# A vision tower's attention by images in array quarters, v placed by DMA, and the experts' up product with w1 stationary

**Profile.** The page is one execution under the profiler, slowest core; times in us unless marked ns, Lnnn a source line. Parts: engine busy times, 40 slices in busy tenths (PEclk is TensorE's granted clock), DMA queues, the critical chain, the costliest instruction groups (busy, mean ns, idle before and its releaser), DMA issues.

```text
span 317.7 us, 6896 instructions
## 1 busy us (share of the span) xinstructions
PE 275.2 (87%) x2086; PEld 241.0 (76%) x2087; DVE 202.8 (64%) x579; ACT 164.1 (52%) x595; POOL 62.4 (20%) x105
## 2 busy tenths in 40 slices
PE   7949999799899799899799897957469999999981
PEld 7928888598688588789588785737359999988871
DVE  2986778828887838887838888045346665655630
ACT  3453687955396964486973489220025344344220
POOL 2640001003001003001003000020512335335221
PEclk9977999699999899999899999885999999999997
DMA  7999200004000003100001009765210221221100
GB/s 256 276 359 428 124 2 2 0 2 140 30 0 0 0 0 109 58 0 0 0 0 56 0 2 387 308 234 221 70 53 12 63 74 43 62 67 36 34 0 0
DMA packets 5583, 27.87 MB, mean 88 GB/s; under 512 B 1431, under 2 KB 2723, under 8 KB 4926
## 3 DMA queue, kind: packets, MB, share of 16 engines
q1 hardware_dynamic: 3486, 17.32, 15.4%
q10 hardware_dynamic: 288, 6.29, 4.8%
q0 software_dynamic: 1792, 4.04, 4.5%
HBM read 24.99 MB, written 3.34 MB: 89 GB/s over the span
## 4 chain that ended last, share of the span: by engine, by line
PE 58%; DVE 19%; ACT 8%; issue 7%; POOL 3%; DMA 1%; DVEq 1%; POOLq 0%
PE psum L415 17%; PE psum L650 11%; PE psum L473 8%; ACT late L744 4%; PE psum L400 4%; PE psum L464 3%; PE psum L638 3%; PE psum L452 3%; PE psum L443 2%; DVE late L931 2%; POOL rstd L1202 2%; PE psum L510 2%; DVE top L902 2%; DVE late L897 2%; PE psum L534 1%
## 5 line engine op out<-in xcount | busy, mean ns | idle before, releaser
L744 ACT ACTIVATE late<-late,top 108x108 f32<-108x108 f32 (+1 forms) x144 | 52.6, 373 | 2.8 <-DVE top L903 2.8
L415 PE MATMUL psum<-xn_hi,wq_parts 128*128 128x288 f32 x144 | 37.2, 326 | 2.8 <-DVE xnB_lo L875 1.9
L1199 POOL TENSOR_SCALAR veps<-mv 96x1 f32<-96x1 f32 x24 | 5.6, 235 | 170.9 <-DVE mv L857 170.3
L650 PE MATMUL psum<-w2s,kT 128*128 x192 | 34.8, 331 | 2.4 <-DVE kT L1123 1.3
L650 PEld LDWEIGHTS psum<-w2s,kT 128*128 128x128 f32 x192 | 30.8, 190 | 4.5 <-issue 4.3
L473 PE MATMUL psum<-wo,oT 128*96 128x192 f32 x144 | 31.2, 373 | 1.1 <-ACT oT L773 1.1
L415 PEld LDWEIGHTS psum<-xn_hi,wq_parts 128*128 128x128 f32 x144 | 25.5, 197 | 5.6 <-issue 2.2
L452 PE MATMUL psum<-ident,late 108*108 108x108 f32 (+1 forms) x144 | 19.5, 260 | 10.9 <-DVE late L911 10.9
L473 PEld LDWEIGHTS psum<-wo,oT 128*96 128x96 f32 x144 | 26.0, 188 | 3.0 <-issue 0.9
L744 ACT ACTIVATION_READ_ACCUMULATOR late<-late,top 108x1 f32 (+1 forms) x144 | 28.3, 196 | 0.0
L817 ACT ACTIVATE qT<-qT 128x512 f32<-128x512 f32 (+1 forms) x32 | 15.0, 517 | 24.9 <-DVE qT L1116 24.9
(11 more groups left out here) (155 smaller groups left out, 629.4 us busy)
## 6 DMA issues: line engine op xcount, KB each, us to landing
w2s<-w SPq DMA_DIRECT2D x1, 4608.0 KB, 14.9
xb<-xT SPq DMA_DIRECT2D x4, 864.0 KB, 6.7
w1A_in<-w ACTq DMA_DIRECT2D x1, 3072.0 KB, 10.7
w1B_in<-w ACTq DMA_DIRECT2D x1, 3072.0 KB, 20.0
late<-b SPq DMA_DIRECT2D x2, 1536.0 KB, 7.0
token_table<-rows SPq DMA_DIRECT2D x4, 432.0 KB, 3.4
late<-w_proj SPq DMA_DIRECT2D x1, 960.0 KB, 5.0
kT<-b SPq DMA_DIRECT2D x1, 768.0 KB, 11.5
```

The costliest lines, as they stand in the source:

```text
L415: mm = pe.matmul(dst, lhsT, rhs, start=(i == 0), stop=(i == len(parts) - 1))
L650: mm = pe.matmul(psum[:, 6, 0:D], hidT[i % 2][:, c * P:(c + 1) * P], w2s[:, bass.ds(e, 1), c, :], start=(c == 0), stop=(c == FCH - 1))
L744: ex = act.activation(head, head, ACT.Exp, bias=top[0:n, u % 3, i:i + 1], scale=LOGIT_SCALE, accum_out=total[0:n, u % 3, i:i + 1])
```

**Starting point.**

| | us |
|---|---|
| median of 3 runs | 319.11 |
| lowest, highest | 318.5, 321.23 |
| the profiled execution | 319.42 |
| its span, first to last instruction | 317.7 |

**Computes.**

```python
h = tok(x, ...)                          # patches of 16x16, five channel mixes, one projection
h = h + attn(layernorm(h))
h = h + ffn(layernorm(h))
# attn: logits = q k^T / SCALE with SCALE = 1/8, so times 8; softmax per image; o; cat @ W_out.T
# ffn:  expert_idx = argmax(softmax(xt @ gate_w + gate_b))
#       y = gelu(xt @ w1[e] + b1[e]) @ w2[e] + b2[e] for the token's own expert e, hidden width 768
```

**Modification.** Attention goes by groups of two images: GROUP = 2, NU = 4 groups of 72 tokens a block, all 12 heads in one step. Scores of an image pair lie at partitions 0 and 64 of two banks, by head halves, so that each matmul covers one quarter (64 x 64) of the array; there is no mask. Turning becomes ordinary matmuls with the identity, one per head and image; attention by v again uses the four quarters. The exponential is one ACT instruction per group, the sum a DVE reduction. v is made by token tiles, copied by ACT to `v_tiles`, and moved by ten SBUF to SBUF DMAs a block to partitions 0 and 64.

All 12 q and k products precede v, the loops are written out, the logits come from turned raw rows with mean, deviation and the sums of the gate's columns applied afterwards (`logits`), and the expert is chosen by comparisons. w1 isn't split: one load of w1 and b1 (`w1_b1`) and the load of b2 are issued on SP after the second x, w2 after the first block. In the experts the first eight tiles belong to experts 0 to 7 by rank under 128, whose lists need no tile counts (`first_lists`); further tiles take `more_lists`. `up` is 12 fp32 matmuls with w1 stationary, x streaming, the last six over half the rows each; its result is the hidden transposed, to which ACT applies GELU with b1 as bias, one instruction per 128 units. For tiles from the ninth ACT copies the expert's w1 to a fixed place. The last rows are sent to the table on ACT's queue, in two DMAs.

```diff
+GROUP = 2
+GT = GROUP * PER_IMAGE
+NU = BT // GT
+HALF = 64
+SPAN = HALF + PER_IMAGE
...
+SIDE_BANKS, TR_BANK, SMALL_BANK = (4, 5), 6, 7
+IDS_BANK, TOTALS_BANK, MORE_BANK, FX_BANKS, Y_BANKS = 4, 5, 6, (7, 4), (5, 6)
+QK = [("q", 0), ("k", 0), ("q", 1), ("k", 1)] + [("q", c) for c in range(2, PAIRS)] + [("k", c) for c in range(2, PAIRS)]
+QK_FIRST = 8
+VALUES = [("v", t, f) for t in range(NT) for f in range(2)]
+OPENING = [("bias",)] + [("tok", t) for t in range(NT)] + [("xt", t) for t in range(NT)] + QK + VALUES
+MIDDLE = ([("tok", t) for t in range(NT)] + [("xt", t) for t in range(NT)] + [("o", 0), ("o", 1)]
+          + QK[0:2] + [("gt", 0)] + QK[2:3] + [("o", 2)] + QK[3:5] + [("gt", 1)] + QK[5:8] + [("gt", 2)] + QK[8:]
+          + VALUES)
+FINAL = [("o", 0), ("o", 1), ("gt", 0), ("o", 2), ("gt", 1), ("gt", 2)]
...
+def image_runs(t):
+    found, tok = [], t * TT
+    while tok < (t + 1) * TT:
+        image, at = divmod(tok, PER_IMAGE)
+        n = min(PER_IMAGE - at, (t + 1) * TT - tok)
+        found.append((tok - t * TT, n, image // GROUP, image % GROUP * HALF + at))
+        tok += n
+    return found
+RUNS = [image_runs(t) for t in range(NT)]
+RUNS_OF = [sum(run[2] == g for runs in RUNS for run in runs) for g in range(NU)]
...
+            def load_x(b):
+                sp.wait_ge(xn_ready, NT * b)
+                sp.dma_start(xb[:, :, :], xT[b]).then_inc(x_here, 16)
+            load_x(1)
+            sp.dma_start(w1s[:, :, :], w1_b1).then_inc(w1_here, 16)
+            sp.dma_start(b2s[:, :, :], b2.partition_broadcast(P)).then_inc(b2_here, 16)
+            def place_values(b):
+                sp.wait_ge(av_full, NU * b)
+                for t in range(NT):
+                    sp.wait_ge(v_ready, NT * b + t + 1)
+                    for at, n, g, to in RUNS[t]:
+                        sp.dma_start(v[to:to + n, g, :], v_tiles[at:at + n, t, :]).then_inc(v_here[g], 16)
...
+            place_values(0)
+            for b in range(NB - 1):
+                if b + 2 < NB:
+                    load_x(b + 2)
+                send_rows(b)
+                place_values(b + 1)
+                if b == 0:
+                    sp.wait_ge(weff_ready[CHANNELS - 1], 1)
+                    sp.dma_start(w2s[:, :, :, :], w2).then_inc(w2_here, 16)
...
+            def scores(g, b):
+                pe.wait_ge(sc_free, NU * b + g + 1)
+                for c in range(PAIRS):
+                    for i in range(GROUP):
+                        t0 = g * GT + i * PER_IMAGE
+                        for k in range(2):
+                            heads_ = slice(DH * k, DH * (k + 1))
+                            mm = pe.matmul(psum[HALF * i:HALF * i + PER_IMAGE, SIDE_BANKS[k],
+                                                c * PER_IMAGE:(c + 1) * PER_IMAGE],
+                                           qT[heads_, c, t0:t0 + PER_IMAGE], kT[heads_, c, t0:t0 + PER_IMAGE],
+                                           start=True, stop=True)
+                mm.then_inc(sc_full, 1)
+            def turn_probs(g, b):
+                pe.wait_ge(probs_ready, NU * b + g + 1)
+                pe.wait_ge(tr_free, NU * b + g + 1)
+                for j in range(HEADS):
+                    for i in range(GROUP):
+                        image = slice(HALF * i, HALF * i + PER_IMAGE)
+                        cols = slice(j * PER_IMAGE, (j + 1) * PER_IMAGE)
+                        mm = pe.matmul(psum[image, TR_BANK, cols], probs[image, g, cols], ident[image, image],
+                                       start=True, stop=True)
+                mm.then_inc(tr_full, 1)
+            def attend(g, b):
+                pe.wait_ge(tr_free, NU * b + g + 2)
+                pe.wait_ge(av_free, NU * b + g + 1)
+                pe.wait_ge(v_here[g], 16 * RUNS_OF[g] * (b + 1))
+                for c in range(PAIRS):
                     for k in range(2):
...
+            def first_lists(t0, t1):
+                for i in range(t0, t1):
+                    known = i < (NB - 1) * NT
+                    mm = pe.matmul(psum[:, IDS_BANK, 0:EXPERTS],
+                                   at_slot[:, i, :] if known else at_rank[:, i - (NB - 1) * NT, :],
+                                   in_first[:, i, :] if known else last_ids[:, i - (NB - 1) * NT, :],
+                                   start=(i == 0), stop=(i == NB * NT - 1))
+                if t1 == NB * NT:
+                    mm.then_inc(ids_full, 1)
...
+            def values_and_scores(b, slot_of):
+                values(0, 0, slot_of(0, 0))
+                all_taken(pe, QK, b if b >= 0 else 0, opening=b < 0)
+                scores(0, b + 1)
+                values(0, 1, slot_of(0, 1))
+                values(1, 0, slot_of(1, 0))
+                scores(1, b + 1)
+                values(1, 1, slot_of(1, 1))
+                if b >= 0:
+                    ranks(b)
+                scores(2, b + 1)
+                values(2, 0, slot_of(2, 0))
+                turn_probs(0, b + 1)
+                scores(3, b + 1)
+                values(2, 1, slot_of(2, 1))
+            values_and_scores(-1, lambda t, f: product(("v", t, f), 0, opening=True))
...
+                def attend_next(g):
+                    turn_probs(g + 1, b)
+                    attend(g, b)
+                if last:
+                    turn_probs(1, b)
+                    pe.wait_ge(sc_free, NU * b + 5)
+                    attend(0, b)
+                    attend_next(1)
+                    attend_next(2)
+                    project_to(0)
+                    attend(3, b)
+                    project_to(1)
+                    turn_rows(0)
+                    project_to(2)
+                    turn_rows(1)
+                    first_lists(0, (NB - 1) * NT)
+                    turn_rows(2)
+                    gate(b, 0, 2)
+                    gate(b, 2)
+                    keep_clock(10, TR_BANK)
+                    ranks(b)
+                    return
+                def turn_tokens(t):
+                    turn_xn(t, product(("xt", t), b), (xn_ready, NT * b + NT + t + 1), xn, 0)
...
+                tokens(0, product(("tok", 0), b))
+                tokens(1, product(("tok", 1), b))
+                turn_probs(1, b)
+                pe.wait_ge(sc_free, NU * b + 5)
+                attend(0, b)
+                tokens(2, product(("tok", 2), b))
+                turn_tokens(0)
+                attend_next(1)
+                turn_tokens(1)
+                attend_next(2)
+                turn_tokens(2)
+                project_to(0)
+                attend(3, b)
+                project_to(1)
+                all_taken(pe, [("xt", t) for t in range(NT)], b)
+                products(*QK[0:2])
+                turn_rows(0)
+                products(*QK[2:3])
+                project_to(2)
+                products(*QK[3:5])
+                turn_rows(1)
+                products(*QK[5:8])
+                turn_rows(2)
+                products(*QK[8:11])
...
+            def more_lists():
+                turn_x(1)
+                pe.wait_ge(in_tile_ready, 1)
+                for i in range(NB * NT):
+                    mm = pe.matmul(psum[:, MORE_BANK, 0:MORE], at_slot[:, i, :], in_tile[:, i, :],
+                                   start=(i == 0), stop=(i == NB * NT - 1))
+                mm.then_inc(ids_full, 1)
...
+            def up(j, between=None):
+                p2, w = j % 2, w1_of(j)
+                if j >= EXPERTS:
+                    pe.wait_ge(w1_ready, j - EXPERTS + 1)
+                pe.wait_ge(fx_ready, j + 2)
                 for c in range(FCH):
+                    at = c // 2 * P
+                    pe.matmul(psum[:, 2 * p2 + c % 2, at:at + SLOT], w[:, c * P:(c + 1) * P], fxA[p2],
+                              start=(c < 2), stop=False)
+                if between is not None:
+                    between()
                 for c in range(FCH):
+                    at, half = c // 2 * P, slice(DB * (c % 2), DB * (c % 2 + 1))
...
+                for c in range(FCH):
+                    if c % 2 == 0:
+                        pe.wait_ge(hid_ready, FCH // 2 * j + c // 2 + 1)
+                    mm = pe.matmul(psum[:, Y_BANKS[j % 2], 0:D], hidT[j % 2][:, c * P:(c + 1) * P],
+                                   w[:, :, c, :], start=(c == 0), stop=(c == FCH - 1))
+            for j in range(FFT):
+                if j + 1 < FFT:
+                    up(j + 1)
+                if j + 2 < FFT:
+                    turn_x(j + 2)
+                down(j)
...
+            def exponentials(g, b):
+                act.wait_ge(sc_free, NU * b + g + 2)
+                act.activation(probs[:, g, :], probs[:, g, :], ACT.Exp, scale=LOGIT_SCALE).then_inc(exp_ready, 1)
...
+            def take_v(t, f, slot):
+                complete(act, slot)
+                cp = act.copy(v_tiles[:, t, f * (HD // 2):(f + 1) * (HD // 2)], acc(slot[0])[0:TT, 0:HD // 2])
+                cp.then_inc(free[slot[0]], 1)
```

(89 more changed lines are left out.)

924 lines of the change are left out of this document (344 added, 580 removed).

**After the run.** New time over old: 0.865, so faster.

The changed kernel takes 276.75 us (median of 4 runs, 274.59 to 278.29) where the one before takes 319.84 beside it (318.5 to 321.23): a ratio of 0.865, with an interval of 0.857 to 0.872. The profiled execution took 278.29 us, its span is 276.5. The forecast was 282.

What follows compares the result with a forecast made beforehand. PE was taken to bound the kernel, waiting 8.1 us a block on softmax steps. 191.7 to the last gate, 16.5 to the first down, 66.3 experts, 6.5 end and 1.7 around make 282.7, said as 282; range 258 to 308.

Steps and rivals of the forecast that it cites:

- Attention: Scores, turning and values on array quarters: 3.2 us a group, 12.8 a block, against 12.0 before.
- my floor of 9.6: Lowest attention time on PE per block: 0.6 scores, 1.2 turning, 0.6 values, 2.4 us a group.
- To the last gate product: Ledger of PE from the start to the last gate: 191.7 us, where the kernel before took 215.7.
- 4.5 + 5: PE's waits: 1.5 us per full block, and 5 us in the last block, where the softmax-to-projection chain is bare.
- w2 now loads early, behind nothing that PE wants: The w2 load, issued earlier, was to delay nothing PE needs; no cost was entered for it.
- The softmax: Per block, exponentials on ACT fall from 20.4 to 2.4 us; DVE in all to about 27, ACT to 18.
- 8.1 us of idle PE: Full block of the kernel before: 48.2 us less 40.1 of PE's ledger, taken as waits for softmax steps.
- Rival C: The vector chain still paces a block, each missed slot holding PE: 3 us more a block, 291; chance 0.14.
- Values by DMA: Moving v by ten DMAs a block costs PE nothing, hidden by patch tiles and the last value products.
- perhaps 1 us late: Last block, without patch tiles: group 2 needs the last v tile, perhaps 1 us late, inside the 5 us of waits.
- Gate to first down: Last gate to first down product: 16.5 us against 24.4, with 5.2 to the lists and the table's rows ending last.
- Experts: Expert tiles: 66.3 us, 4.8 less than before, with a period of 4.3 and up at 2.1.

Runs made afterwards that it cites:

- experiment 1: Changed kernel with the loops of the three attention steps turned round, so all matmuls of one array quarter come in a row: 345.89 us, ratio 1.082.
- experiments 2 and 5: Changed kernel with w2's load one block later (2): 278.22 us; changed kernel with w2 in eight pieces during the q and k products (5): 270.73 us.
- experiments 9 and 10: Kernel before with one exponential per unit, no maximum, sum on DVE (9): 325.24 us; that also without w1's splitting (10): 383.38 us once, output not the reference's.
- experiment 7: Changed kernel with one DVE copy of the scores from PSUM in place of maximum and subtraction: 276.19 us, ratio 0.864.
- (4): Changed kernel without the softmax maximum and subtraction, ACT taking the exponential straight from PSUM: 285.92 us, ratio 0.895.

**Why the prediction was right.**

The time was forecast as 282 and is 276.75; against the ledger the span is 276.5 in place of 281.0. Not each step was right.

**Attention: mechanism right, term too large.** I took 3.2 us a group, 12.8 a block; it measured 2.3 and 9.1, just under my floor of 9.6. Quarters work at the same time in scores and values (0.58 and 0.70 us for 48 instructions, 12 to 15 ns each, 2.5 to 3 times as fast as one quarter after another), and only if neighbours in the queue lie in different quarters (experiment 1). Turning takes 0.92 from two row tiles into one bank; tile by tile it takes 1.58. I had set the rule of the Trainium skill ("TensorEngine Tiling (Array Packing)", Gotcha 1), by which different row tiles can't access one PSUM bank at a time, at 0.3 us a group more. The trace doesn't bear out a wholly serial turning: with the tiles in turns it is 1.7 times as fast. The rule itself is left open, since 48 instructions of 36 columns at 2.4 GHz are 0.72 us, an estimate by which writes that take turns would still fit into 0.92, and no run turns into two banks. The gain over the forecast is 4 x 3.7 = 14.8 us.

**To the last gate product: 185.1 in place of 191.7.** The 14.8 us came through only in part. First product 24.0 in place of 23.5. A v product took 0.96 to 1.05 us and not 0.85, some 3.6 us over 24 of them. Waits, forecast at 4.5 + 5, were 0.3, 3.0 and 1.0 us of stalls in the blocks, 0.3 elsewhere in the last one and 1.3 at the opening's end, for a softmax (38.07 to 39.40): 5.9. The low clock, priced at 1.9 us at the opening alone, cost 2.5 more behind the stall (44.6 - 39.1 - 3.0) and about 2.9 in the last block (half of the 6.8 us at 1.2 GHz, less the stall in it). That is 0.5 + 3.6 - 3.6 + 5.4 - 14.8 = -8.9, where -6.6 was measured; of the 2.3 left, turning tiles at 0.31 us in place of 0.25 are 1.3, and the rest I can't place.

**"w2 now loads early, behind nothing that PE wants": failed.** This is the one step with a real error. Early in time, it ran beside the attention of the second block, and PE stalled there; it cost 5.5 to 6 us (experiments 2 and 5). By the timing of the packets what PE wanted was its own instructions. I had counted the 576 instructions a block for their time and not for their code.

**The softmax: its size near, its role wrong.** DVE fell to 20 to 23 us in a block (forecast 27) and ACT to 16 (18). But I named the softmax chain, ACT's exponentials above all, as what PE waited for before; experiments 9 and 10 show DVE's queue, in which 1.2 us pieces of w1's splitting and the small operations of the gate stood ahead of softmax steps. Nor were there 8.1 us of idle PE to win in a block, but 3.95, with 1.9 more from the clock. The change takes work off DVE's queue as well, 36 us to 20, so the sum didn't suffer; that is luck. Rival C, the vector chain as the pace, is refused by experiment 7.

**Values by DMA: right.** No wait for v stands in the chain, in the last block neither; the 1.01 us there, which lay where I expected "perhaps 1 us late", are a stall of the issue in mid-sequence.

**Gate to first down: 17.8 us in place of 16.5.** To the lists it took 5.15 us (185.09 to 190.24) for the 5.2 forecast. That the table's rows end last and not the lists was wrong: the last row's DMA left at 188.12, and lands at about the time when the lists end. The gather's transfer starts at 191.05, 1.1 us earlier than 6.1 + 0.93 after the gate, since the rows landed sooner. up(0) took it back: from 195.61 to 200.11 with the other lists inside, 4.5 us for the 2.6 forecast, its full products alone 2.93 at the low clock.

**Experts: 67.1 us in place of 66.3.** The period is 4.53, with up 1.34 + 0.87 = 2.21 (forecast 2.1), GELUs of 375 ns, 2.25 a tile (2.2), and w1's copy 1.19 (bound 1.6). ACT isn't the bound. The end took the 6.5 us forecast.

That the forecast fell within 2% is in part luck: an attention term 14.8 us too large stood against a stall, a low clock and v products that I had not priced or had priced low.

**What to carry to other kernels.**

Small matmuls in parts of the array pay only where neighbours in PE's queue lie in different parts: with the same 576 instructions a block the kernel takes 276.75 us in one loop order and 345.89 in the other. Where PE executes many short instructions, keep megabyte loads out of that stretch and put them beside long matmuls; an "issue" gap in mid-sequence during a load is the sign to look for. Read idle time and clock from the profile before naming what an engine waits for: a remainder of one's own ledger is not a wait. And before freeing an engine of work, look at what else stands in its queue: a pass removed from DVE gave nothing (7), and moving a bank's release into ACT's queue cost 9 us (4).
